# Order of TensorE's work in the two edge-sum stages: feature mixing ahead of each batch's sums

### Which function is being tuned?

```python
z = jnp.einsum('ni,hoi->nho', h, W1)                    # 4 heads of 64
alpha = _segment_softmax(leaky(es[src] + ed[dst]), dst, n)
m = segment_sum(alpha[:, :, None] * z[src], dst, n)     # sums stage 1, H = 4
...
out = segment_sum(alpha2[:, None] * z2[src], dst, n)    # sums stage 2, H = 1

# the mixing of the same layer, 8 heads of 64
qkv = x @ w_qkv
k = inst_norm(k); v = inst_norm(v)
dots = einsum('bhnd,bhne->bhde', k, v)                  # in stage 1 (MixingKeys)
out = einsum('bhnd,bhde->bhne', q, dots) / n            # in stage 2 (MixingQueries)
out = out @ w_out + b_out
```

### What was edited?

In both stages TensorE's part of the mixing in a slot is put ahead of its two waits and of that batch's sums. No other engine's program changes.

```diff
                 def slot(b, u, i, windows):
+                    mix.tensor(pe, i, u)
                     pe.wait_ge(s.hot_ready, b + 1)
                     pe.wait_ge(s.weights_ready, b + 1)
                     edge_sum(pe, b, u, t, s, W)
-                    mix.tensor(pe, i, u)
                 edge_loop(pe, slot, until=NT)
```

### Where does the old version spend its time?

The page is one execution under the profiler, slowest core; times in us unless marked ns, Lnnn a source line. Parts: engine busy times, 40 slices in busy tenths (PEclk is TensorE's granted clock), DMA queues, the critical chain, the costliest instruction groups (busy, mean ns, idle before and its releaser), DMA issues. The chain is left out here.

```text
span 4539.9 us, 64822 instructions
## 1 busy us (share of the span) xinstructions
PE 3259.1 (72%) x17445; PEld 2344.1 (52%) x17446; DVE 2304.4 (51%) x3995; ACT 1544.8 (34%) x3523; POOL 1604.7 (35%) x1581
## 2 busy tenths in 40 slices
PE   5888787669978879999868566666545666641993
PEld 2466666338856657777657344444343444431662
DVE  3588888875542212222359765555574444351333
ACT  1344444105532212222249444444103444420330
POOL 1177777000001100000000377777006777724004
PEclk9999999889989989999965688888656676755996
DMA  3366666110020000000025233333262333352113
GB/s 117 127 190 193 189 193 192 55 38 13 6 79 1 0 1 1 0 0 0 5 84 176 91 94 93 91 90 93 70 223 84 100 100 100 101 172 90 55 59 105
DMA packets 194938, 393.76 MB, mean 87 GB/s; under 512 B 35481, under 2 KB 96136, under 8 KB 194824
## 3 DMA queue, kind: packets, MB, share of 16 engines
q0 software_dynamic: 82432, 244.34, 18.7%
q1 hardware_dynamic: 112424, 148.40, 10.0%
HBM read 344.22 MB, written 48.79 MB: 87 GB/s over the span
## 5 line engine op out<-in xcount | busy, mean ns | idle before, releaser
L502 POOL DMA_INDIRECT sums_rows<-z_table,sums_index x880 | 923.4, 1049 | 261.5 <-issue 251.0
L568 PE MATMUL sums_p_sum<-sums_weighted,sums_hot 128*128 128x260 f32 (+1 forms) x1760 | 584.7, 491 | 440.7 <-DVE sums_weighted L2136 382.3
L568 PEld LDWEIGHTS sums_p_sum<-sums_weighted,sums_hot 128*128 128x128 f32 x1760 | 416.9, 246 | 596.7 <-issue 506.9
L502 POOL DMA_INDIRECT attend_first_rows<-kv_table,attend_first_index x440 | 452.1, 1028 | 130.8 <-issue 125.5
L2136 DVE TENSOR_TENSOR sums_weighted<-sums_rows,second_odds 128x1024 f32<-128x1024 f32 x220 | 270.2, 1228 | 410.1 <-DMA sums_rows<-z_table,sums_index 210.1
L557 PE MATMUL attend_first_p_look<-first_node,attend_first_hotT 128*128 x888 | 227.1, 400 | 125.4 <-DVE attend_first_product L667 124.8
L521 ACT ACTIVATE sums_distance<-kept_lane,edges_rel 128x128 f32<-128x128 f32 x888 | 283.3, 389 | 3.1 <-PEq L124 1.7
L1375 ACT ACTIVATE experts_act<-experts_pW,experts_offset,experts_scale 128x640 f32<-128x640 f32 x160 | 141.4, 884 | 409.3 <-PE experts_pW L1422 409.3
L1337 DVE SCALAR_TENSOR_TENSOR experts_y<-experts_pS,experts_gate,experts_y 128x256 f32<-128x256 f32 x200 | 96.8, 484 | 348.0 <-PE experts_pS L1446 348.0
L557 PEld LDWEIGHTS attend_first_p_look<-first_node,attend_first_hotT 128*128 128x128 f32 x888 | 163.9, 194 | 188.1 <-issue 169.1
L2023 PE MATMUL odds_banks<-odds_es_parts,odds_hots 128*128 128x100 bf16 (+1 forms) x2688 | 183.6, 231 | 96.2 <-DVE odds_hots L1871 60.5
(11 more groups left out here) (413 smaller groups left out, 6037.7 us busy)
## 6 DMA issues: line engine op xcount, KB each, us to landing
odds_cast<-rows_dram SPq DMA_DIRECT2D x224, 256.0 KB
sums_rows<-z_table,sums_index POOLq DMA_INDIRECT x880
mix_qkv<-project_first_outs SPq DMA_DIRECT2D x25, 384.0 KB, 2.5
slots<-route_zeros SPq DMA_DIRECT2D x60, 128.0 KB
slot_experts_rows<-slots SPq DMA_DIRECT2D x60, 128.0 KB
results<-slot_experts_y SPq DMA_DIRECT2D x58, 128.0 KB
attend_first_rows<-kv_table,attend_first_index POOLq DMA_INDIRECT x440, 3.7
kv_table<-project_first_outs SPq DMA_DIRECT2D x25, 256.0 KB, 2.0
```

The lines of the kernel that those rows point to most:

```text
L502: pool.indirect_dma_start(t.rows[:, n, m, :], None, table, bass.IndirectOffsetOnAxis(ap=t.index[:, u, at:at + 1], axis=0)).then_inc(s.rows ...
L568: ins = pe.matmul(t.p_sum[:, u % 2 * BP + m, 0:width], t.hot[:, u % DEEP, c, :], t.weighted[:, u % 2, c, 0:width], start=n == 0, stop=n == ...
```

### What were the times without the change?

| what | value |
|---|---|
| median of 3 runs | 4554.81 us |
| profiled execution, its span | 4541.79 us, 4539.9 us |
| busy: PE, DVE, POOL, ACT | 3259.1, 2304.4, 1604.7, 1544.8 us |
| first sums stage (H = 4) | from 2565 us |
| last weighing of the second (H = 1) starts | 4004.5 us |
| POOL busy in 2800 to 2900 us, in 3700 to 3800 us | 79.23 us, 77.54 us |
| granted clock of PE in the same two stretches | 0.88, 0.70 |
| gathers L502, both stages: 880, mean, idle before | 1049 ns, 261.5 us (251.0 of it "issue") |
| first stage's projection L1689, two rounds | 4.59 us, 4.86 us |

### Did it help?

Run time went down by 0.9%.

The kernel after the change takes 4514.15 us (median of 5 runs, 4505.29 to 4521.9), that of before 4552.35 us (median of 5, 4550.14 to 4564.52): 38.2 us less, ratio 0.991 (95% interval 0.9897 to 0.9923).

The account below looks back on a forecast made before the run. The prediction took VectorE's serial chain to bound the first stage before, GpSimd's gathers after, and gathers the second stage throughout. It summed (23.5 - 21.9) x 25 = 40 us saved, second stage 0, giving 4512 us, range 4495 to 4535.

Parts of the forecast that it names:

- this wait: First stage: VectorE sits 3.19 us a round until PE finishes the projection queued behind the first batch's sums.
- this hole: First stage: PE idles 5.52 us before the first batch's sums; the 4.6 us projection fits almost wholly into it.
- The second stage gives nothing: Second stage, attention with one head: GpSimd's gathers bound it, PE's order frees nothing, counted as 0.
- The size of the chain's gain: First stage, each round: VectorE's serial work shortens by 3.2 us or a little more, to about 20.1 us.
- The new limit: First stage after the change: GpSimd's gathers and index copy, 20.4 us, plus 1.5 us, a round of 21.9 us.
- collisions: First stage: gathers starting beside a VectorE product run 1.02 us longer; about 3.2 us a round before, 1.5 us left.
- The round before: First stage in the old order: a round read as 23.35 us, entered as 23.5 in the saving.
- a little more with the drain: End of the first stage: a small saving, given no number, on top of the 40 us from 25 rounds.
- The way to the slower side: Both stages: projection waits for ScalarE's copy, first sums held 1 us, gathers slowed more; 4575 us, chance of slower 0.04.

### Why was the prediction right, and where its terms were off?

**The cause.** In the first sums stage (four heads) VectorE runs a serial chain. In each of 25 loop rounds (a round is four batches of four gathers) it added the sums of the first batch and then waited about 3 us, 71.5 us in all, for the mixing's projection. TensorE had queued it behind those sums, although in the round read it had idled 5.5 us just before them, with the projection's input ready for 4.2 us of these. Moving only that projection ahead gave 4513.51 us, the full change 4514.15, against about 4552 before; moving everything else but it gave 4550.84. The prediction named this wait, this hole and this stage, and 4512 us.

**The second stage gives nothing.** Forecast 0; measured from its first gather to its last weighing 577.6 us before and 578.3 after. There VectorE waits for gathered rows in either order, 174.2 us before and 212.7 after; the 37.5 us of waits for TensorE that the new order took away came back as waits for rows.

**Who sets the pace.** The prediction took VectorE's chain as the limit before, and GpSimd's gathers as the limit after. With a quarter of the first stage's gathers left out the old order went from 4552.95 to 4543.33 us only, and the new order from 4514.15 to 4439.0 us. So GpSimd held back about half of what the shorter chain brings a round, 2.21 us instead of 4.34, and more of the whole time: 38 us were gained with all gathers, 104 with three quarters of them.

**The size of the chain's gain was too small.** The prediction shortened the chain by 3.2 us "or a little more", to about 20.1 us. With three gathers a batch, where GpSimd has time to spare, the round fell by 4.34 us, from 22.83 to 18.49. The wait for the projection was 2.8 us a round there. The missing part is VectorE's other wait for TensorE, for the sums of the round's first batch: it fell from 2.1 to 0.6 us a round (with all gathers from 51.3 to 14.4 us between 2565 and 3160 us). In the old order these sums came after 5.5 us of idle time and took 3.83 us, at a granted clock of 0.50 (the 1.2 GHz level). In the new order's round at 2850 us they came right behind the projection and took 1.92 us, at a granted clock of 1.00 (2.4 GHz). The stretches, before and after (from:to us, length, busy time of PE, its weight loads, DVE, ACT and POOL, then the granted clock):

```profile
2866.50:2868.00 1.50, 1.47 (x4) 1.18 (x5) 1.36 (x3) 0.00 (x0) 1.20 (x2) 0.50 0.15 33
```

```profile
2852.50:2854.30 1.80, 1.80 (x10) 1.57 (x9) 1.10 (x2) 0.00 (x0) 1.19 (x3) 1.00 0.33 96
```

Over the 25 rounds these sums took 3.2 to 3.8 us before and 1.9 to 2.9 after. The Trainium skill, "TensorE: Matmul & The Clock Gate", section "Part 1: The HAM clock gate (the "warmup" mystery)", describes a gate that halves the array's clock when TensorE has been little busy; the trace agrees, 3.83 against 1.92 us for the same eight matmuls. The slow clock didn't go away, it moved to work for which VectorE hardly waits: to the projection's start (0.50 in 2848.0 to 2849.5; the projection took 4.59 us before and 4.63 after), and to the sums of the third and fourth batch, 2.0 us each in the round of before, 3.18 and 3.83 us just ahead of the round at 2850. Over 2550 to 3200 us the granted clock even fell, from 0.85 to 0.81.

**The new limit was put too high.** The prediction had a round of 21.9 us: 20.4 for sixteen gathers and the index copy (GpSimd's copy of the next row numbers, once a round), and 1.5 for collisions, which are gathers that run longer because they start beside a VectorE product. The average round, from the first and last start of VectorE's take-up of the projection, was (3127.9 - 2573.2) / 24 = 23.11 us before and (3086.6 - 2584.9) / 24 = 20.90 after. The 20.4 counted one gap too many: 16 x (0.95 + 0.30) us, and 0.07 for the copy (from one gather's end to the next start it is 0.37 us with the copy and 0.30 without), are 20.1. The collisions cost 1.1 us a round, not 1.5: the stage's 440 gathers took 446.5 us where 440 x 0.946, the median gather, are 416.2, that is 30 us in 27.5 rounds; before they took 484.0, so 68 us, 2.5 a round and not 3.2. That most collisions would become short was right: 61 gathers took 1.5 us or more before, 9 after. 20.1 and 1.1 make 21.2, the pace of the gathers over the whole stage; the rounds from the first take-up to the last held 15.8 gathers each and not 16, as VectorE used up in them the batch that GpSimd was ahead at their start.

**The round before was put too long in the sum.** The prediction read a round of 23.35 us and took 23.5 for (23.5 - 21.9) x 25 = 40; with its own 23.35 that is 36. Measured are 23.11 - 20.90 = 2.21 us a round.

**The ends of the stage went the other way.** The prediction added "a little more with the drain". 24 rounds saved 24 x 2.21 = 53 us, but 11 us came back: from the last take-up of the projection to the last weighing 63.2 us after, 55.6 before; from the first gather to the first take-up 20.1 after, 16.5 before. At the end of the stage the reading is this: before, GpSimd ran a batch or two ahead of VectorE during the mixing, and the last rounds, which carry none, used up that stock; a kernel that is bound by the gathers has no stock to use. At the start there is no hole: TensorE waited 19.01 us for a transfer of weights, then did the projection, and VectorE waited 6.27 us for the sums behind it:

```profile
2583.94 1.00 DVE L580 TENSOR_TENSOR edges_sums<-edges_sums,sums_p_sum 128x260 f32 x2 [6.27 <-PE sums_p_sum L568]
```

In all, 53 - 11 = 42 us, where the prediction had 40. The total came out nearly right by luck: a saving per round that was put too low (1.6 us for 2.2) met an end effect that was put at nearly nothing.

**The way to the slower side** (the projection waits for its input and holds up the first batch's sums) didn't occur: in the new order TensorE's matrix loads waited 3.7 us for the projection's input in the whole first stage. In the first round the sums were held behind the projection for another reason, the transfer above.

### What carries over to other kernels?

When two engines hand work back and forth, look for the pair "idle hole before item 1, and a consumer waiting for item 2 behind it": item 2 goes into the hole if its inputs are ready, and item 1 may then run at the higher granted clock, as here (3.83 to 1.92 us). Price the gain by the next limit, not by the wait removed: here the chain got 4.3 us a round shorter, as the runs with fewer gathers show, and the round only 2.2. An engine that shows no idle time is not for that reason the limit: to learn it, take a quarter of its work away and see whether the time moves.

### What did the runs show of the hardware?

A gather that GpSimd issues while VectorE runs a product of two operands in SBUF ends about 0.8 us after that product, whether it started early or late in it: in the first stage of the two traces this holds for all 220 gathers that start 0.06 to 1.08 us behind such a product's start (0.81 to 0.85 us). The 22 that start with the product (at most 0.05 us ahead of it or 0.03 behind) took 0.94 to 0.95 us, and the product then mostly 1.26 to 1.29 us in place of 1.23, as in the new order's gather at 2850.46 and product at 2850.43. In the new order the product from 2853.32 to 2854.55 and the gather that starts at 2854.21 end so: 2855.36, 1.15 us instead of 0.95. In the old order a gather started at 2865.18, just behind the start of a product that ran from 2865.07 to 2866.30, and took 1.97 us, to 2867.15. A VectorE operation of the same shape with one operand in PSUM does it no harm: 39 gathers that start 0.06 us or more into one took 0.94 to 0.97 us. In the old order:

```profile
2852.90 1.23 DVE L1629 TENSOR_TENSOR sums_mix_centred<-sums_mix_banks,sums_mix_mean 128x1024 f32<-128x1024 f32 x1
...
2853.61 0.95 POOL L502 DMA_INDIRECT sums_rows<-z_table,sums_index  x1 [0.30 <-issue]
```

The Trainium skill says in "SBUF — State Buffer", section "Who interferes with whom", that a VectorE instruction with two SBUF inputs contends with a GpSimd instruction that reads SBUF, and that one with at most one SBUF input, outside the 2-port perf modes, doesn't. The traces agree on both, with the gather as GpSimd's instruction and except for the 22 that start with the product.

This gives the gathers an odd property that was not expected. As nearly every collision ends at a fixed time after VectorE's product, GpSimd is drawn into step with VectorE. In the old order it did its sixteen gathers in just the 23.1 us of VectorE's chain, its gathers stretched by 2.5 us a round; it showed no wait for buffers, and VectorE only 4.4 us of waits for rows from its first take-up of the projection to its last. The time from the end of the last gather of a round's third batch to that batch's weighing grew from 3.5 us to 12.6 us in round 13 and then stayed between 10.9 and 13.0 up to round 25; it was not the buffers that stopped it, for with three gathers a batch, where they do, it reached 16 to 18 us. The stretch was a symptom there and not the cause: with three gathers a batch it was small in the old order too (323.1 us for 330 gathers, 0.4 us a round), and the round stayed at 22.83 us. There one gather a round waits for a buffer and starts just when it comes free, together with the next product (the rows below, from that kernel). That the two lock in step is the reading of these traces; no run varied it alone.

```profile
2864.25 0.94 POOL L502 DMA_INDIRECT sums_rows<-z_table,sums_index  x1 [3.56 <-DVE sums_weighted L2141]
2864.26 1.24 DVE L2141 TENSOR_TENSOR sums_weighted<-sums_rows,second_odds 128x1024 f32<-128x1024 f32 x1
```
